# Splitting x of the coming unit on GpSimd at other positions, gate shares two positions earlier, and expert bias rows on all partitions

**Trace summary.** One profiled execution on the slowest core, in us unless ns is written; L12 is line 12 of the kernel. 1 busy time (PEld: TensorE's weight loads), 2 busy tenths in 40 slices (PEclk: granted clock), 3 DMA queues, 4 the chain that ended last, 5 costly groups with the idle time before them and its releaser, 6 DMA issues. The chain is left out here.

```text
span 2876.3 us, 95525 instructions
## 1 busy us (share of the span) xinstructions
PE 2682.5 (93%) x37206; PEld 2272.2 (79%) x37206; DVE 1858.2 (65%) x6088; ACT 1406.6 (49%) x4726; POOL 669.7 (23%) x1011
## 2 busy tenths in 40 slices
PE   3899999979999999999999988999999999999998
PEld 3788888858888888888888877777777777777776
DVE  7667666746666676666667655566566656666666
ACT  2455545535555555555555544444444444444443
POOL 2022224402222222222222212222222222222220
PEclk7999999989999999999999989899899989989999
DMA  3433434236554654555465520000000000000000
GB/s 126 139 132 126 137 130 159 92 124 202 171 170 161 200 177 161 194 177 165 156 202 184 170 101 6 7 7 7 7 7 7 7 7 7 7 7 7 6 7 10
DMA packets 130782, 278.54 MB, mean 97 GB/s; under 512 B 18118, under 2 KB 47046, under 8 KB 124328
## 3 DMA queue, kind: packets, MB, share of 16 engines
q1 hardware_dynamic: 123848, 252.66, 26.7%
q0 software_dynamic: 3584, 14.70, 1.4%
q10 hardware_dynamic: 3008, 6.39, 0.7%
HBM read 175.12 MB, written 98.57 MB: 95 GB/s over the span
## 5 line engine op out<-in xcount | busy, mean ns | idle before, releaser
L971 POOL TENSOR_TENSOR prob<-prob,rinv 128x512 f32<-128x512 f32 x256 | 260.0, 1041 | 830.7 <-DVE rinv L1017 828.9
L1423 ACT ACTIVATE forget<-f_ps 128x16 f32<-128x16 f32 x512 | 94.3, 184 | 503.6 <-PE f_ps L1252 503.5
L907 ACT ACTIVATE prob<-prob,nmax 128x512 f32<-128x512 f32 x256 | 184.4, 721 | 164.7 <-DVE nmax L1009 164.7
L1573 DVE TENSOR_REDUCE i_ps<-i_ps 128x16 f32<-128x32 f32 x512 | 102.3, 200 | 181.5 <-PE i_ps L1264 154.3
L1024 DVE COPY dist<-dist_ps 128x320 f32<-128x320 f32 x256 | 124.9, 488 | 121.2 <-PE dist_ps L727 121.2
L1333 PE MATMUL ffn_ps<-weh,hs 128*128 128x512 f16 x512 | 200.1, 437 | 0.0
L1468 POOL TENSOR_TENSOR now<-share,now 128x128 f16<-128x128 f32 x248 | 106.4, 429 | 384.3 <-DVE hs L1587 301.6
L1252 PE MATMUL f_ps<-hs,whh 128*128 128x32 f16 x4096 | 181.9, 178 | 0.0
L1252 PE MATMUL g_ps<-hs,whh 128*128 128x32 f16 x4096 | 181.6, 178 | 0.0
L1252 PE MATMUL o_ps<-hs,whh 128*128 128x32 f16 x4096 | 181.5, 178 | 0.0
L1564 DVE SCALAR_TENSOR_TENSOR acc<-ffn_ps,pick,acc 128x128 f32<-128x128 f32 x512 | 173.9, 342 | 2.4 <-PE ffn_ps L1333 2.1
(11 more groups left out here) (242 smaller groups left out, 8735.8 us busy)
## 6 DMA issues: line engine op xcount, KB each, us to landing
skew<-dist SPq DMA_DIRECT2D x256, 320.0 KB, 2.7
prob<-skew SPq DMA_DIRECT2D x256, 256.0 KB, 2.9
raw<-in_w_dram SPq DMA_DIRECT2D x48, 1024.0 KB, 5.4
part<-context SPq DMA_DIRECT2D x34, 1024.0 KB, 5.4
context<-split POOLq DMA_DIRECT2D x8, 1024.0 KB, 5.1
x_raw<-in_xT_dram SPq DMA_DIRECT2D x8, 512.0 KB, 6.2
x<-in_xT_dram ACTq DMA_DIRECT2D x4, 1024.0 KB, 9.5
raw_w<-in_wqkvo_dram SPq DMA_DIRECT2D x4, 1024.0 KB, 6.4
```

The costliest lines, as they stand in the source:

```text
L907: act.activation(prob[:, i, :], prob[:, i, :], ACT.Exp, scale=-1.0, bias=nmax[:, i:i + 1], accum_out=total[:, i:i + 1]).then_inc(exp_done, 1)
L971: pool.tensor_tensor(prob[:, i, :], prob[:, i, :], rinv[:, i:i + 1].to_broadcast([P, L]), ALU.mult).then_inc(prob_done, 1)
```

**Old kernel.**

| what | value |
| --- | --- |
| time, median of 3 | 2877.87 us |
| profiled execution, its own time | 2878.31 us |
| its span in the profile | 2876.3 us |
| TensorE (PE) busy | 2682.5 us, 93% |
| VectorE (DVE) busy | 1858.2 us, 65% |
| ScalarE (ACT) busy | 1406.6 us, 49% |
| GpSimd (POOL) busy | 669.7 us, 23% |
| granted clock of TensorE, mean | 0.951 |
| granted clock, 1700 to 2700 us | 0.90 |

**Task.**

```python
x = x + attention(mixture(x, cond, ...), ...)
# recurrence over the 512 positions, h0 = cond, c0 = 0
xW = x @ Wx + b                                  # the "gate shares"
def step(h, c, xw_t):
    a = xw_t + h @ Wh
    i, f, o = sigmoid(a[:, :H]), sigmoid(a[:, H:2*H]), sigmoid(a[:, 2*H:3*H])
    g = tanh(a[:, 3*H:])
    c = f * c + i * g
    return o * tanh(c), c
# feed-forward on the hidden states: one of 8 experts for each token
probs = softmax(hs @ router_w + router_b)
idx = argmax(probs); gate = probs[idx]
out = x + gate * (hs @ expert_w[idx] + expert_b[idx])
```

**Patch.** POOL splits the high half of x of the coming unit at position 14 of the unit before (for the unit after next, counted from the running one), the first low half at position 15, and the second low half at position 1; the splits were at positions 1, 2 and 3. The share terms start at position 1 and end at 12. In each chunk the two matmuls with `xs_l` now come last, and each waits for its own low half. For the first of these units the split is made before the loop. The tile of the expert biases has 128 partitions in place of 2; POOL clears it once, two rows are loaded, and the bias matmul contracts over all 128.

```diff
-        self.ones2 = s.sb("ones2", [2, P], F16)
+        self.ones2 = s.sb("ones2", [P, P], F16)
...
-        rows = s.sb("rows", [2, EK], F16)
+        rows = s.sb("rows", [P, EK], F16)
...
         def share_step(n):
 
-            return 3 + n // 4
+            return 1 + n // 4
...
-            sp.dma_start(rows[:, :], ahead.rows16).then_inc(experts_in, 16)
+            sp.wait_ge(rows_clear, 1)
+            sp.dma_start(rows[0:2, :], ahead.rows16).then_inc(experts_in, 16)
...
                     if c == 0:
-                        pe.wait_ge(xs_done, KD * sub + KD)
-                w, x, k = [(w, x, k) for w, x in ((wxh, xs_h), (wxh, xs_l), (wxl, xs_h)) for k in range(KD)][n]
+                        pe.wait_ge(xs_hi_done, sub + 1)
+                if c == 0 and n >= 4:
+                    pe.wait_ge(xs_done, KD * sub + n - 3)
+                w, x, k = [(w, x, k) for w, x in ((wxh, xs_h), (wxl, xs_h), (wxh, xs_l)) for k in range(KD)][n]
...
+            def split_high(sub):
+
+                pool.tensor_copy(xs_h[:, :, :, :], x_of(sub)).then_inc(xs_hi_done, 1)
+
+            def split_low(sub, k):
+
+                when(xs_hi_done, sub + 1)
+                pool.tensor_tensor(xs_l[:, k, :, :], x_of(sub)[:, k, :, :], xs_h[:, k, :, :], ALU.subtract
+                                   ).then_inc(xs_done, 1)
+
...
+                if i == SB - 2 and sub < SUBS - 2:
+                    split_high(sub + 2)
+                if i == SB - 1 and sub < SUBS - 2:
+                    split_low(sub + 2, 0)
                 if sharing and i == 1:
-                    pool.tensor_copy(xs_h[:, :, :, :], x_of(sub + 1)).then_inc(xs_hi_done, 1)
-                if sharing and i in (2, 3):
-                    k = i - 2
-                    when(xs_hi_done, sub + 2)
-                    pool.tensor_tensor(xs_l[:, k, :, :], x_of(sub + 1)[:, k, :, :], xs_h[:, k, :, :], ALU.subtract
-                                       ).then_inc(xs_done, 1)
+                    split_low(sub + 1, 1)
...
+            pool.memset(rows[:, :], 0.0).then_inc(rows_clear, 1)
+            when(share_full, GC)
+            split_high(1)
+            split_low(1, 0)
             turns(pool, body)
```

More of the change, by code:

```diff
@@ L1176, in recurrence @@
         share_ps, ffn_ps = (s.ps("share_ps"), rx_ps), [s.ps(f"ffn_ps{i}") for i in range(2)]
-        experts_in = s.sem("experts_in")
+        experts_in, rows_clear = s.sem("experts_in"), s.sem("rows_clear")
         hi_ready, h_ready, lo_ready = s.sem("hi_ready"), s.sem("h_ready"), s.sem("lo_ready")
```

**Outcome.** Run time went down by 4.9%.

The kernel after takes 2737.48 us (median of 4, 2736.57 to 2738.34) beside 2878.27 us before. The ratio is 0.9505, with a 95% interval of [0.9486, 0.9524]. That is 140.8 us less; the forecast was 2766 us and at best 2742 us.

The account below looks back on a forecast made before the run. The serial recurrence loop was to bound the kernel: 32.3 us for sixteen steps plus 0.4 us makes 32.7 us a unit, 3.3 us less. Over 31 units 102 us, taken as 112: 2877.9 - 112 = 2766 us, range 2742 to 2805 us.

Parts of the forecast that it names:

- the 112 us that were forecast: Whole kernel: 3.3 us less per unit, 102 us over 31 units, taken as 112 us with unit 0 and long clock falls.
- both waits go: TensorE's waits on POOL at position 3 (1.58 us) and position 0 (1.44 us) were both to vanish.
- the clock: After each wait the granted clock goes from 1.00 to 0.50 for some microseconds, making steps there longer than the loop.
- the bias rows were held to be neutral: Bias matmul: no work added, the same 512 columns streamed and rows cleared once; no gain counted.
- a step of the loop: Recurrence in mid-unit: three steps in 6.07 us, 2.02 us a step, so 32.3 us for sixteen.
- 0.4 us on top: Each unit after the change: 0.4 us over the loop's 32.3 us, giving 32.7 us.
- 0.3 us for the transposes: Position 1, transposes now with four share terms: estimated 0.3 us over the loop.
- 0.1 us for position 0: Position 0, a unit's start: estimated 0.1 us remaining over the loop.
- the allowance: Added to 102 us to make 112 us: unit 0 gains a wait, units with two long clock falls gain more.
- light positions would hold the clock down: Positions 13 to 0 pull the clock to 0.50 through the share terms: near 3000 us; called unlikely, slower 0.02.
- leave a fall: Milder form: the clock's fall at the unit's start remains, about 2800 us; no chance of its own given.

**Why the kernel gained 141 us, and not the 112 us that were forecast.**

**What removed the time.** The main cause is the two waits of TensorE on GpSimd in each unit of 16 steps. With both put back by moving two GpSimd jobs, and nothing else, the kernel took 2838.6 us in place of 2737.5 us: 101 us of the 141 us. The wait for the second low half of x alone costs 44.6 us, all of it waiting (1.39 us in each of 31 units, clock at 1.00). The wait for the last share at a unit's start alone costs 54.9 us, 35 us of waiting and 21 us of steps behind it in which the granted clock is at 0.50, 1.2 GHz. With the two-row bias put back as well the kernel took 2865.9 us, another 27 us. How much each is worth depends on the order: with the two-row bias alone put back the kernel took 2753.2 us, so beside it the two waits cost 113 us. The last 12 us, up to the 2878 us of the kernel before, go with the positions and the order of the gate shares, and no run isolates them.

**Right: both waits go.** The forecast said that the low halves of x would come one position before their terms and the last share two positions before the unit ends. After the change neither wait is in the trace; they were 49.3 and 44.7 us of TensorE's idle time before. The second low half is ready 0.83 us before its reader.

**Right in kind: the clock.** The forecast said that the clock falls after the waits and would stay up without them, also through the positions without share terms. It is 1.00 from 1750 us on, and it was about 0.91. It had a fall after each wait. That was too simple. Already in the kernel before the clock stays at 1.00 from the wait for x that ends at 2003.87 us until 2028 us. Put back alone, the wait for the share brings a fall, the wait for x none; with both put back, some units have the fall behind the wait for x only.

**Wrong, and the step that made the forecast fail: the bias rows were held to be neutral.** The change also gives the tile of the expert biases 128 partitions in place of two, all but two of them zero. The forecast said that no work is added because the matmul streams the same 512 columns, and gave this part of the change no gain. But the weight load that follows the two-row one starts 0.32 us after it, and only 0.03 us after one with 128 rows, and the matmuls on either side of the bias matmul lie 0.18 us further apart. Where the share terms fill a step this delays the loop: the steps after the bias matmuls of positions 4, 8 and 12 take 2.12 to 2.13 us and not 1.97 us. With the two-row bias put back into the kernel after, it took 2753.2 us, 15.7 us more. That lies within the 2742 to 2805 us of the forecast; the time with the padded rows lies below them. And with the rows on 128 partitions as the only change, the kernel before fell from 2875.9 to 2842.5 us, 33.4 us, since stretches at 0.50 became shorter too.

**The rest of the sum.** The forecast took 2.02 us for a step of the loop, from three steps in mid-unit, and so 32.3 us for sixteen, and with 0.4 us on top 32.7 us for a unit after the change. One of the three was a step behind a bias matmul (2.13 us), though only four in sixteen are. With the waits gone and the two-row bias kept a unit takes 32.39 us, 0.3 us less than 32.7 us, or 10 us over 31 units; with the padded rows it takes 31.88 us. Of the 0.4 us on top, 0.3 us for the transposes was right, for that step took 2.24 us, and 0.1 us for position 0 was not needed. The forecast also took one unit of 35.97 us before for all of them, where units 1 to 30 average 36.4 us. That is another 0.4 x 31 = 13 us, for which it had allowed 10 us. So 15.7 us for the bias rows, 10 us for the unit and 3 us for the allowance make the 28.5 us between 2766 us and 2737.5 us.

**The stories that did not come.** That light positions would hold the clock down and make it 3000 us, or leave a fall and make it 2800 us, is ruled out by the clock at 1.00 through all units from the second on.

**What to carry to other kernels.**

When TensorE and a serial loop are nearly in balance, lay the length of every step of the period side by side before taking a mean: the steps at 2.13 us among those at 1.97 us pointed to the bias matmul, whose own duration was ordinary. Here a matmul over two rows took no longer by itself but held up the weight load behind it, and padding it with zero rows gave 15.7 us here, or 33.4 us in the kernel before, where the clock also falls. A helper's job on the path should be issued a full step before its reader, if it starts only when the step's last signal comes: one position later, the split of x cost 44.6 us.

**What the runs showed of the hardware that was not expected.**

- A two-row weight load delays the full load behind it: 0.32 us in place of 0.03 us, though the two-row matmul itself takes 384 ns and the padded one 376 ns. The step is 0.15 to 0.16 us longer for it where share terms fill it.
- Two waits of about the same length differ in what they do to the clock. As the only one of its unit, an idle time of 1.42 us at the unit's start is followed by a granted clock of 0.83 and then 0.50 in the next 4 us; one of 1.22 us, at position 2, leaves it at 1.00. They differ in length and also in what TensorE does around them, since the positions 13 to 15 and 0 have no share terms. Which of these counts was not tried. With both in a unit it can be the other way round: 1.00 for 8 us behind the wait of 1.42 us, then 0.89 and 0.50 behind that of 1.22 us.
- The waits and the two-row matmul are more than additive: the two-row bias costs 15.7 us without the waits and 27.3 us with them (clock 0.95 to 0.93). Why the falls last longer with it, whether by its idle hand-over or by its few rows, stays open.
